# Gate weights by repeating transfers, expert products grouped by tile form, and a fused root on VectorE

## The chip, the cores and the metric

The kernel runs on one core of a Trainium2 chip. The metric is the device time of one execution in microseconds (us). The core has five engines that run their own instruction streams and wait for each other on semaphores: TensorE (PE, matrix products into PSUM), VectorE (DVE), ScalarE (ACT), GpSimd (POOL) and SyncE (SP, which here issues the DMAs).

## The reference

Tokens are looked up in a table (64 columns of it), go through a layer norm and a gated matrix memory (an xLSTM-like recurrence), and then through a transformer block with a mixture of experts. Batch 32, 512 tokens, width 64, all in float32. What matters here is the last part and the norms:

```
flat    = rmsnorm(x, ln2_w)                       # 1 / sqrt per token
probs   = softmax(flat @ router_w.T)              # 8 experts
tp, ti  = top_k(probs, 2);  tp = tp / (sum(tp) + 1e-9)
weights = sum(tp * one_hot(ti, 8))                # the gate weights, 8 per token
for e in range(8):                                # hidden width 170
    hh  = silu(flat @ w1[e].T) * (flat @ w3[e].T)
    out = out + weights[:, e:e+1] * (hh @ w2[e].T)
```

Ahead of it stand two layer norms, the norm of the memory's output and two rms norms; each divides by a root that is worked out per token.

## The kernel before

The 32 batch rows are worked in 16 pairs. A pair is 1024 tokens: in the "transposed" layout it is a tile of 128 partitions (2 batches x 64 columns) by 512 tokens, in the "token" layout 128 partitions by 8 groups of tokens.

The work on a pair is cut into some 130 small **steps**, whose letter is the stage: f (gather of the table rows), g (norm, gates and projections), m (the memory recurrence), q (query and key rotation), b (attention: b6 to b21 are score products with row maxima, b23 to b30 the second score products with the exponentials), a (attention output and residual), e (router and gate weights), x (the gates applied to the experts' input), h, c and d (the experts). The stages are pipelined by software: in one pass a different pair stands in each stage (`SKEW`: f 0, g 1, m 2, q 2, b 3, a 4, e 4, h 4, x, c and d 5 passes late). 21 passes run; the first six and the last five are written out, ten run in a loop.

Within a pass each engine has its own hand-written list of steps: `ORDER` for TensorE (and SP, which picks its own out of it), `READ_ACT`, `READ_DVE` and `READ_POOL`. The PSUM has eight banks; some stages own banks between two steps (`BUSY`), the others get a free one by their place in `ORDER`, and a step first waits until its bank's last reader is through (`before`). Two banks serve the score products: b6 to b21 alternate between two of them, and DVE's maximum (`nm`, L1015) frees one.

Gates: at the end of a pass the eight gate weights per token are worked out on DVE (step e12), split by DVE into three bfloat16 pieces (`wp`), transposed by TensorE and copied by ScalarE to `wT` (e3). In the next pass eight gain steps x0 to x7 multiply `wT` by a selector `sele`, which spreads one expert's weights over 64 partitions in PSUM, and DVE multiplies that by the experts' input `xh` into `xg` (L1133), one of six ring buffers.

Experts: hidden width 170 is 128 + 42, so a pair of experts makes three chunks, two of 128 and a shared one of the two rests; 12 chunks c0 to c11. Chunk j has three products: "up" (w1 by xh, 64 rows of the array, one batch on either half), "h3" (w3 by xg, the same form; for a shared chunk 64 by 64), and "down" (w2 by hh, 64 columns). ScalarE forms the silu of "up", DVE multiplies it with "h3" into hh (L1140). Step c_k runs h3 of chunk k; step d_k runs up of chunk k+1 and down of chunk k-1. The shared chunk is last of its three and is preceded by a product of one column.

Roots: at four places (g, mh, ml, b) DVE makes a first guess of 1/sqrt by integer arithmetic (`rsqrt_guess`, three instructions) and POOL refines it by three Newton rounds of four instructions each (`newton`, L336 to L343). The readers are POOL's products at g3, m14, m17 and a38 and DVE's at m14 and m17.

Each matrix product has a tile form, written in the rows below as rows*columns of the array: 64*128, 128*64, 128*128, 24*64 and so on.

## Time and profile before

| | |
|---|---|
| median of 3 runs | 1609.85 us (1609.79 to 1610.95) |
| profiled execution | 1607.67 us |
| its span | 1605.9 us, mean granted TensorE clock 0.952 |
| busy TensorE | 1414.9 us (88%) |
| busy DVE | 1121.5 us (70%) |
| busy ScalarE | 810.9 us (50%) |
| busy POOL | 668.2 us (42%) |
| HBM | 27.87 MB read, 14.02 MB written, 26 GB/s over the span |

Busy shares are means over the whole span. The kernel has a ramp in which the pipeline fills, 12 full passes of about 89 us, and a drain in which the stages run empty, so a pass is what to look at; the pass used below begins and ends with step b6, at 483.32 and 572.38 us. Instructions that only wait or issue a DMA are not counted as busy.

### The profile page before, as it was taken

What the parts mean: (1) busy time and instruction counts of PE and PEld (TensorE: products, weight loads), DVE (VectorE), ACT (ScalarE), POOL (GpSimd) and SP (SyncE); (2) the same over time, 40 slices, a digit from 0 to 9 for tenths busy, and PEclk for the clock granted to TensorE, in tenths of its full rate; (3) what the DMA queues carried; (4) which work ended last, traced back from release to release, by engine and by line L of the source; (5) the groups of instructions that cost most, each with busy time, mean ns of one, the idle gap of its engine ahead of it and who ended that gap; (6) DMA issues with size and microseconds to landing.
All of it is one profiled execution on the core that took longest, in us unless ns stands there. A gap on an engine that the chain in (4) does not pass through costs nothing.

```text
span 1605.9 us, 27216 instructions
## 1 busy us (share of the span) xinstructions
PE 1414.9 (88%) x8658; PEld 659.0 (41%) x8720; DVE 1121.5 (70%) x2380; ACT 810.9 (50%) x1227; POOL 668.2 (42%) x1245
## 2 busy tenths in 40 slices
PE   0556777999999999999999999999999999999988
PEld 0233353434444444534444444435344444433322
DVE  2326657777777777787777777877777777857454
ACT  0332526465564738374655638283745647363532
POOL 4457374626354453536364444535263424321000
PEclk9756878999999999999999999999999999999989
DMA  4002020202020020302020200202020201111000
GB/s 116 7 7 51 2 51 2 52 9 52 3 52 7 26 31 8 51 8 51 8 48 4 49 8 15 43 8 51 8 51 1 51 2 32 21 30 25 7 7 7
DMA packets 39910, 42.61 MB, mean 27 GB/s; under 512 B 23040, under 2 KB 33664, under 8 KB 38272
## 3 DMA queue, kind: packets, MB, share of 16 engines
q1 hardware_dynamic: 35760, 37.71, 10.2%
q0 software_dynamic: 4096, 4.20, 3.3%
q8 instruction: 31, 0.51, 0.1%
q14 instruction: 23, 0.19, 0.0%
HBM read 27.87 MB, written 14.02 MB: 26 GB/s over the span
## 4 chain that ended last, share of the span: by engine, by line
PE 67%; ACT 13%; DVE 7%; issue 7%; POOL 3%; DMA 1%; SPq 1%; ACTq 0%; DVEq 0%; POOLq 0%
PE psum L408 61%; PE psum L414 4%; ACT pr L766 3%; ACT L800 2%; DVE nm L1015 2%; ACT sl L800 1%; ACT L687 1%; PE psum L492 1%; ACT L692 1%; ACT ab L692 1%; DVE hh L1140 1%; DMA ks<-kscr 1%; DVE hc L977 1%; ACT stT L714 1%; DVE mt L971 1%
## 5 line engine op out<-in xcount | busy, mean ns | idle before, releaser
L800 ACT ACTIVATE sl<-psum 128x1024 f32<-128x1024 f32 x192 | 196.1, 1021 | 282.4 <-PE psum L408 282.1
L1140 DVE TENSOR_TENSOR hh<-psum,sl 128x1024 f32<-128x1024 f32 x192 | 234.2, 1220 | 82.2 <-PE psum L408 52.4
L1015 DVE TENSOR_REDUCE nm<-psum 128x1 f32<-128x384 f32 (+3 forms) x384 | 214.5, 596 | 105.2 <-PE psum L408 104.2
L408 PE MATMUL psum<-xg,w 64*128 64x512 f32 (+2 forms) x1152 | 240.6, 582 | 2.3 <-DVE hh L1140 2.3
L408 PE MATMUL psum<-xh,w 64*128 64x512 f32 x768 | 217.7, 635 | 7.0 <-ACT sl L800 7.0
L408 PE MATMUL psum<-hh,w 128*64 128x512 f32 x768 | 207.0, 625 | 0.4 <-DVE hh L1140 0.4
L766 ACT ACTIVATE pr<-psum 128x512 f32<-128x512 f32 (+1 forms) x352 | 172.1, 563 | 67.1 <-PE psum L408 67.1
L408 PE MATMUL psum<-maskb,identb 128*128 128x128 bf16 x1024 | 198.6, 224 | 5.2 <-issue 2.7
L408 PE MATMUL psum<-qs,ks 128*128 128x256 bf16 (+3 forms) x482 | 115.6, 304 | 29.9 <-ACT pr L766 19.3
L1181 POOL DMA_INDIRECT x<-in_table,idxc x128 | 123.0, 961 | 40.3 <-issue 38.1
L1133 DVE TENSOR_TENSOR xg<-psum,xh 128x512 f32<-128x512 f32 x128 | 86.2, 684 | 75.4 <-PE psum L408 75.4
L1246 POOL TENSOR_TENSOR t<-t 128x512 f32<-128x512 f32 (+1 forms) x32 | 40.4, 1263 | 219.3 <-DVE t L1007 219.0
L408 PE MATMUL psum<-ks,qs 128*128 128x128 bf16 (+3 forms) x480 | 117.9, 306 | 12.7 <-DVE nm L1015 9.2
L408 PE MATMUL psum<-xT,proj 128*128 128x512 f32 x192 | 116.4, 694 | 8.1 <-ACT mn L679 3.3
L336 POOL TENSOR_TENSOR mt<-mt 128x8 f32<-128x8 f32 (+1 forms) x96 | 19.8, 207 | 232.6 <-DVE mt L325 227.6
L408 PEld LDWEIGHTS psum<-maskb,identb 128*128 128x128 bf16 x1024 | 102.5, 100 | 19.5 <-issue 18.6
L408 PEld LDWEIGHTS psum<-xg,w 64*128 64x128 f32 (+1 forms) x1152 | 79.6, 161 | 63.8 <-issue 47.1
L408 PEld LDWEIGHTS psum<-xh,w 64*128 64x128 f32 x768 | 66.2, 186 | 83.3 <-issue 70.3
L408 PEld LDWEIGHTS psum<-qs,ks 128*128 128x128 bf16 x512 | 49.6, 98 | 122.6 <-ACT pr L766 78.6
L408 PE MATMUL psum<-pr,va 128*32 128x512 f32 (+3 forms) x1024 | 96.7, 450 | 0.2 <-ACT pr L766 0.2
L408 PEld LDWEIGHTS psum<-hh,w 128*64 128x64 f32 x768 | 39.8, 136 | 133.6 <-issue 114.8
L408 PEld LDWEIGHTS psum<-ks,qs 128*128 128x128 bf16 x512 | 51.9, 102 | 100.9 <-DVE nm L1015 51.0
(225 smaller groups left out, 2400.1 us busy)
## 6 DMA issues: line engine op xcount, KB each, us to landing
qs<-qscr SPq DMA_DIRECT2D x32, 256.0 KB
qscr<-qp SPq DMA_DIRECT2D x16, 384.0 KB, 2.5
qs<-qscr SPq DMA_DIRECT2D x32, 128.0 KB
out<-ot SPq DMA_DIRECT2D x32, 128.0 KB, 2.0
kscr<-kp SPq DMA_DIRECT2D x16, 192.0 KB, 2.7
ks<-kscr SPq DMA_DIRECT2D x16, 192.0 KB
x<-in_table,idxc POOLq DMA_INDIRECT x128
ks<-kscr SPq DMA_DIRECT2D x16, 128.0 KB
```

The lines of the kernel that those rows point to most:

```text
L336: pool.tensor_tensor(out=tiny[2], in0=tiny[4], in1=tiny[4], op=ALU.mult).then_inc(s[name], 1)
L408: return pe.matmul(out, lhsT, rhs, start=start, stop=stop, **k)
L414: last = pe.transpose(misc[:, t * P:(t + 1) * P], src(t), ident[:, :])
L492: last = pe.transpose(misc[:, (j - lo) * P:(j - lo + 1) * P], dlt[:, j, :], ident[:, :])
L692: act.activation(ab[:, 1:3, :], ab[:, 1:3, :], ACT.Ln, bias=1.0).then_inc(s["gln"], 1)
L766: act.activation(pr[:, q % 2, h:h + m, 0:w], ering[u % 3][:, 0:m * w].rearrange("p (h w) -> p h w", w=w), ACT.Exp).then_inc(s["pexp"], 1)
L800: act.activation(sl[:, u % 2, :, :], h1pair, ACT.Silu).then_inc(s["silu"], 1)
L1015: dve.tensor_reduce(out=nm[:, t, b * NH + h:b * NH + h + m], in_=sring[u % 2][:, 0:m * w].rearrange("p (h w) -> p h w", w=w), axis=AX, op= ...
L1133: tt(out=xg[:, k % RING, :], in0=misc[:, :], in1=xh[:, :], op=ALU.mult).then_inc(s["xg"], 1)
L1140: tt(out=hh[:, k % 2, :, :], in0=h3pair, in1=sl[:, k % 2, :, :], op=ALU.mult).then_inc(s["hh"], 1)
L1181: pool.indirect_dma_start(out=x0[:, g, :], out_offset=None, in_=a["table"], in_offset=bass.IndirectOffsetOnAxis(ap=idxc[:, g:g + 1], axis= ...
L1246: tt(out=qr[0:rows, x, :], in0=t1[0:rows, x, :], in1=t2[0:rows, x, :], op=ALU.add).then_inc(s["qr"], 1)
```

## The change

*Gates.* The float32 gate weights are transposed as they are (four transposes, no split into pieces) and copied to `wT` [16, 512]. SP writes `wT` to scratch memory (`wscr`) and reads it back by 16 transfers a pass, each of which repeats one row of 512 weights over 64 partitions, straight into the ring `xg`. POOL multiplies `xg` by `xh` in place. The gain steps, the selector and its load and DVE's product are gone; the steps x0 to x7 are now SP's and POOL's.

*Roots.* `rsqrt` does guess and three rounds on DVE in 11 instructions, each waiting for the one before it; rounds have three instructions instead of four by fused forms. POOL's `newton` is gone.

*Products by tile form.* Step c_k now runs up of chunk k+1 and then h3 of chunk k, step d_k only down of chunk k-1, and the order lists put steps of like form side by side. The shared chunk is first of its three and the one-column product is gone. The memory products m2 and m3 (and m4 and m5), which use the two row halves of the array, are issued alternately as one step with two banks. Silu of chunk k+1 follows c_k on ScalarE. All four order lists are new, and `BUSY` with them; a new `behind` merges the waits for several banks.

```diff
-        def rsqrt_guess(site, n, tiny):
-            dve.tensor_scalar(out=tiny[2].bitcast(i32), in0=tiny[0].bitcast(i32), scalar1=1, scalar2=None,
-                              op0=ALU.arith_shift_right).then_inc(s[site + "_bits"], 1)
...
-        def newton(site, n, tiny):
...
+        def rsqrt(site, n, tiny):
+            name, v, y, u = site + "_r", tiny[0], tiny[4], tiny[2]
...
+            for r in range(3):
+                dve.wait_ge(s[name], upto(name, n, 3 * r + 2))
+                dve.scalar_tensor_tensor(out=u, in0=y, scalar=-0.5, in1=y, op0=ALU.mult,
+                                         op1=ALU.mult).then_inc(s[name], 1)
+                dve.wait_ge(s[name], upto(name, n, 3 * r + 3))
+                dve.tensor_tensor(out=tiny[3], in0=u, in1=v, op=ALU.mult).then_inc(s[name], 1)
+                dve.wait_ge(s[name], upto(name, n, 3 * r + 4))
+                dve.scalar_tensor_tensor(out=y, in0=tiny[3], scalar=1.5, in1=y, op0=ALU.add,
+                                         op1=ALU.mult).then_inc(s[name], 1)
...
+                    if step == "e3":
+                        sp.wait_ge(s["wT"], upto("wT", n))
...
+                        sp.dma_start(wscr.rearrange("b e t -> (b e) t"), wT[:, :]).then_inc(s["w_out"], 16)
+                    if step[0] == "x":
+                        k = int(step[1:])
+                        if k == 0:
+                            sp.wait_ge(s["w_out"], full("w_out", n))
...
+                        if k >= RING:
+                            sp.wait_ge(s["pe_h3"], upto("pe_h3", n, 3 * ((k - RING) // 2) + 3))
+                        for b in range(2):
+                            sp.dma_start(xg[D * b:D * b + D, k % RING, :],
+                                         wscr[b, k, :].partition_broadcast(D)).then_inc(s[f"wb{k}"], 16)
...
-                    if c == "x":
-                        pe.wait_ge(s["wT"], upto("wT", n))
-                        for b in range(2):
-                            last = mm(misc[D * b:D * b + D, :], sele[0:PIECES * NE, k * D:(k + 1) * D],
-                                      wT[0:PIECES * NE, b, :])
...
+                        if k + 1 < NCH:
+                            up(n, k + 1)
+                        if part:
+                            pe.wait_ge(s["hh"], upto("hh", n, k))
...
-                            mm(h3pair[:, 0, 0:1], w3[0:D, k, :], xg[0:D, (2 * pair) % RING, 0:1])
...
-                        if k + 1 < NCH:
-                            up(n, k + 1)
-                        if k:
-                            down(n, k - 1)
+                        down(n, k - 1)
...
-                        dve.tensor_copy(out=wp[:, :, 0, :], in_=x[13]).then_inc(s["wp"], 1)
...
-                        dve.wait_ge(s["pe_gain"], upto("pe_gain", n, NTH[step]))
-                        tt(out=xg[:, k % RING, :], in0=misc[:, :], in1=xh[:, :], op=ALU.mult).then_inc(s["xg"], 1)
...
+                    if step[0] == "x":
+                        k = int(step[1:])
+                        if k == 0:
+                            pool.wait_ge(s["xh"], upto("xh", n))
+                        pool.wait_ge(s[f"wb{k}"], full(f"wb{k}", n))
+                        tt(out=xg[:, k % RING, :], in0=xg[:, k % RING, :], in1=xh[:, :], op=ALU.mult).then_inc(s["xg"], 1)
```

How the new lists stand on the engines, in the pass after the five that fill the pipeline. Each line is one instruction, or so many alike (x), with its source line, its output and its inputs.

TensorE, where the first chunks of a pass begin; xh,w1 is up, xg,w3 is h3, hh,w2 is down, qT,kT are m2 and m3, ktok,utok are m4 and m5, wT,sele a gain. Before:

```order
L408 MATMUL psum<-xh,w1 128x512 x2
L408 MATMUL psum<-hh,w2 64x512 x2
L408 MATMUL psum<-qT,kT 128x128 x8
L408 MATMUL psum<-xg,w3 128x512 x2
L408 MATMUL psum<-ktok,utok 128x128 x4
L408 MATMUL psum<-wT,sele 64x512 x2
L414 MATMUL psum<-ident,yT 128x128 x4
L408 MATMUL psum<-xg,w3 128x1
L408 MATMUL psum<-xg,w3 64x512 x4
L408 MATMUL psum<-xh,w1 128x512 x2
L408 MATMUL psum<-hh,w2 64x512 x2
```

After:

```order
L432 MATMUL psum<-xh,w1 128x512 x2
L432 MATMUL psum<-xg,w3 64x512 x4
L438 MATMUL psum<-ident,x2 128x128 x4
L432 MATMUL psum<-xh,w1 128x512 x2
L432 MATMUL psum<-xg,w3 128x512 x2
L432 MATMUL psum<-qT,kT 128x128 x8
L432 MATMUL psum<-xh,w1 128x512 x2
L432 MATMUL psum<-xg,w3 128x512 x2
L432 MATMUL psum<-hh,w2 64x512 x4
L432 MATMUL psum<-wo,hnT 128x128 x4
L432 MATMUL psum<-ktok,utok 128x128 x7
```

Gain and one-column product are gone, up and h3 stand together, and two downs stand together.

DVE, in the middle of the pass at step a37 (the norm ahead of the router); nm are the maxima that free the score banks, bt the root's small tiles, hh the expert products. Before:

```order
L1015 TENSOR_REDUCE nm<-psum 128x1 x2
L1133 TENSOR_TENSOR xg<-psum,xh 128x512
L1054 TENSOR_REDUCE bt<-ab 128x8
L1057 TENSOR_SCALAR bt<-bt 128x8
L320 TENSOR_SCALAR bt<-bt 128x8
L322 TENSOR_SCALAR bt<-bt 128x8
L325 TENSOR_SCALAR bt<-bt 128x8
L1140 TENSOR_TENSOR hh<-psum,sl 128x1024
```

After:

```order
L1038 TENSOR_REDUCE nm<-psum 128x1 x2
L1077 TENSOR_REDUCE bt<-ab 128x8
L1080 TENSOR_SCALAR bt<-bt 128x8
L337 TENSOR_SCALAR bt<-bt 128x8
L340 TENSOR_SCALAR bt<-bt 128x8
L344 SCALAR_TENSOR_TENSOR bt<-bt 128x8
L347 TENSOR_TENSOR bt<-bt 128x8
L349 SCALAR_TENSOR_TENSOR bt<-bt 128x8
```

The last three come twice more; the whole refinement now stands on DVE between two maxima.

POOL, where a pass begins; the t1, qp and kp lines are the key and query rotation (b38 to b41), the st lines the root of step g2, xc the norm's product (g3), dlt the memory's (m5). Before:

```order
L1257 TENSOR_TENSOR kp<-t1,kp 64x512
L336 TENSOR_TENSOR st<-st 128x8
L338 TENSOR_TENSOR st<-st 128x8
L340 TENSOR_TENSOR st<-st,half3 128x8
L343 TENSOR_TENSOR st<-st 128x8
```

After:

```order
L1246 TENSOR_TENSOR xg<-xg,xh 128x512 x2
L1256 TENSOR_TENSOR t1<-t2,qp 128x512
L1256 TENSOR_TENSOR t1<-t2,kp 64x512
L1262 TENSOR_TENSOR qp<-t1,qp 128x512
L1262 TENSOR_TENSOR kp<-t1,kp 64x512
L1246 TENSOR_TENSOR xg<-xg,xh 128x512 x2
L1205 TENSOR_TENSOR xc<-xc,st 128x512
L1208 TENSOR_TENSOR dlt<-dlt,wexp 128x896
```

Two gate products stand ahead of the rotation and two behind it, and the root's twelve instructions are gone.

## Rows read from the trace of the kernel before

**Rows 1.** The page's chain of waits: shares of the span by engine.

```profile
PE 67%; ACT 13%; DVE 7%; issue 7%; POOL 3%; DMA 1%; SPq 1%; ACTq 0%; DVEq 0%; POOLq 0%
```

**Rows 2.** Busy time by stretch, whole span: length, busy us (x instructions), clock, DMA.

```profile
0.00:280.70 280.70, 159.75 (x803) 89.84 (x809) 141.28 (x297) 97.57 (x158) 144.81 (x248) 0.76 0.17 34
280.70:1351.20 1070.50, 1021.80 (x6494) 476.09 (x6540) 829.01 (x1776) 609.84 (x925) 485.01 (x916) 1.00 0.14 26
1351.20:1605.90 254.70, 233.31 (x1365) 93.08 (x1371) 151.20 (x307) 103.49 (x146) 38.37 (x83) 0.98 0.09 19
```

**Rows 3.** The same view, one loop pass cut into middle, tail and head.

```profile
483.32:523.30 39.98, 39.31 (x234) 17.50 (x234) 30.48 (x64) 17.59 (x24) 16.81 (x41) 1.00 0.08 6
523.30:548.14 24.84, 21.63 (x173) 10.15 (x172) 20.21 (x45) 20.93 (x36) 9.46 (x13) 1.00 0.04 11
548.14:572.38 24.24, 23.93 (x143) 11.98 (x139) 18.34 (x39) 12.27 (x19) 14.69 (x26) 1.00 0.36 76
sum 89.06, PE 84.87 PEld 39.64 DVE 69.03 ACT 50.80 POOL 40.95; mean PE 28.29 PEld 13.21 DVE 23.01 ACT 16.93 POOL 13.65
```

**Rows 4.** TensorE in order of time: start us, us, engine, line, work [idle before <-releaser].

```profile
549.44 1.13 PE L408 MATMUL psum<-xh,w 64*128 64x512 f32 x4 [0.31 <-ACT sl L800]
550.40 1.02 PE L408 MATMUL psum<-xg,w 64*128 64x512 f32 x4
...
553.56 1.13 PE L408 MATMUL psum<-xh,w 64*128 64x512 f32 x4
554.62 1.08 PE L408 MATMUL psum<-hh,w 128*64 128x512 f32 x4
555.63 1.38 PE L408 MATMUL psum<-qT,kT 64*128 64x128 f32 x13
...
558.68 0.40 PE L408 MATMUL psum<-wT,sele 24*64 24x512 bf16 x2
559.02 0.65 PE L414 MATMUL psum<-ident,yT 128*128 128x128 f32 x4
559.60 1.40 PE L408 MATMUL psum<-xg,w 64*128 64x1 f32 x10
560.93 1.13 PE L408 MATMUL psum<-xh,w 64*128 64x512 f32 x4
```

**Rows 5.** DVE groups, whole span: xcount | busy us, mean ns | idle us.

```profile
L1133 DVE TENSOR_TENSOR xg<-psum,xh 128x512 f32<-128x512 f32 x128 | 86.2, 684 | 75.4 <-PE psum L408 75.4
```

**Rows 6.** DVE in order of time, two linked small instructions.

```profile
505.31 0.17 DVE L959 SCALAR_TENSOR_TENSOR mt<-mt 128x8 f32<-128x8 f32 x1
505.51 0.17 DVE L962 TENSOR_SCALAR mt<-mt 128x8 f32<-128x8 f32 x1
```

**Rows 7.** GpSimd in order of time: first of twelve root instructions, then their reader.

```profile
494.58 0.20 POOL L336 TENSOR_TENSOR bt<-bt 128x8 f32<-128x8 f32 x1 [3.84 <-DVE bt L325]
...
497.93 1.04 POOL L1215 TENSOR_TENSOR pr<-x,bt 128x512 f32<-128x512 f32 x1
```

**Rows 8.** GpSimd groups, whole span: 512-column products.

```profile
L1223 POOL TENSOR_TENSOR ht<-ht,nscale 128x512 f32<-128x512 f32 x16 | 20.3, 1266 | 1.3
```

**Rows 9.** DVE and GpSimd side by side, and all xc subtractions (min/median/max ns).

```profile
543.78 2.17 DVE L917 TENSOR_TENSOR_SCAN ek<-wdec,ek 128x512 f32<-128x512 f32 x1
...
543.61 1.26 POOL L1191 TENSOR_TENSOR wqx<-wexp,qT 128x512 f32<-128x512 f32 x1
...
L860 DVE TENSOR_TENSOR xc<-x,st x16: 691/692/1768, 35.4 to 1263.4; 128x512 f32<-128x512 f32 x16
```

**Rows 10.** ScalarE in order of time, the tail: exponentials and a table load.

```profile
537.29 2.06 ACT L766 ACTIVATE pr<-psum 128x512 f32<-128x512 f32 x4 [1.30 <-PE psum L408]
...
547.07 1.28 ACT L800 ACT_TABLE_LOAD   x1
```

**Rows 11.** The DMA queue in order of time; and the page's row of the output.

```profile
560.53 1.73 SPq L387 DMA_DIRECT2D qs<-qscr  x4
...
out<-ot SPq DMA_DIRECT2D x32, 128.0 KB, 2.0
```

More of the change, by code:

```diff
@@ L220, in tower @@
         for step in TENANTS:
[L221 removed]
+            at = ORDER.index({"m3": "m2", "m5": "m4"}.get(step, step))
             free = [bank for bank in range(8) if not taken(bank, at)]
@@ L629, in program @@
                         pe.wait_ge(s["xh"], upto("xh", n))
-                        for bank in (2, 3):
-                            for name, value in before(step, bank, it, stages):
+                        for name, value in behind(step, (2, 3), it, stages):
                                 pe.wait_ge(s[name], value)
```

254 lines of the change are left out of this document (119 added, 135 removed), and 6 rows, old and new, of the table ORDER.

## The prediction

> **What bounds the kernel now.** I read the chain of waits first: TensorE carries 67% of it, ScalarE 13%, VectorE (DVE) 7%, GpSimd (POOL) 3% [rows 1]. An average of that kind may hide stages with other limits, so I cut the span. The ramp lasts 280.7 us and TensorE is busy for 159.75 of them at a mean granted clock of 0.76; the drain lasts 254.7 us with 233.31 busy; between them lie 1070.5 us at full clock with 1021.8 busy [rows 2], which are 12 full passes of 89.2 us. Then I cut one pass in three [rows 3]. In the middle (16 score steps, the two halves of the recurrence, four to five expert chunks) TensorE is busy 39.31 of 39.98 us. In the head (gates, projections, first chunks) it is 23.93 of 24.24. In the tail (exponentials, last chunks, router) it is only 21.63 of 24.84, while ScalarE is busy for 20.93 and DVE for 20.21: here the chain goes through the exponentials. So TensorE time that is removed comes back whole in head and middle, and hardly in the tail. DVE stands at 69.03 of 89.06 and POOL at 40.95: DVE has 20 us to spare in a pass, but in the middle only 9.5.
>
> **TensorE, per pass.** Five edits, all removals.
> *The gains.* A gain step (two matmuls of the weights with the selector) takes 0.34 us from its start to the next (at 558.68 to 559.02) [rows 4], of which I put 0.20 on the step and the rest on the changes of tile form around it: 8 x 0.20 = 1.6.
> *The dummies.* A shared chunk with its one-column matmul takes 1.33 us from start to start (at 559.60 to 560.93) [rows 4], the same chunk product in another form 0.96 (at 549.44 to 550.40) [rows 4]. I give 0.25 of the 0.37 to the dummy: 4 x 0.25 = 1.0.
> *The memory pairs.* The scores and states of the two batches run one behind the other: 13 records in 1.38 us (at 555.63) [rows 4], 0.106 each and 30 a pass, 3.2 us. An expert product on the two row halves shows 4 records of 512 columns in 0.96, thus 0.06 for 128 columns. Interleaved, 30 x (0.106 - 0.06) = 1.4 at best, nothing at worst; I take 0.9, nearer to the expert rows, since these are the same two row halves.
> *The grouping.* Counted in the order of the loop body, the changes of tile form fall from 77 to 56. An expert product takes 0.96 us when the next is of the same form and 1.06 when it is not (at 553.56 to 554.62) [rows 4]; the gain's remaining 0.14 is the other end. 21 x 0.10 to 0.14 = 2.1 to 2.9; I take 2.9, since most of the changes that go lie between steps as short as the gain.
> *The transposes of the gate weights* become four float32 ones for eight bfloat16 ones: I count nothing; they lie in the tail, where ScalarE's chain covers them.
> Sum 1.6 + 1.0 + 0.9 + 2.9 = 6.4 (ends 4.7 and 6.9), so about 78.5 of busy time for 84.87.
>
> **DVE.** The eight products out of PSUM go: 0.684 each by the group [rows 5], some 0.65 from start to start, 5.2 us. The four splitting instructions of the gate weights go, 1.0. In their place the root is a chain of 11 at four sites. Two linked instructions of this size start 0.20 apart [rows 6], so a chain takes 2.2, and the guess that is there today some 0.4: 4 x 1.8 = 7.2. Net +1.0, about 70 of DVE in a pass. That is little, but it is not spread evenly: three of the four chains now stand in the middle, with more of the memory normalization. There DVE goes from 30.5 to some 37 us.
>
> **POOL and DMA.** The refinement leaves POOL: from its first instruction to its reader's start 3.35 us [rows 7], four times, 13.4. It receives eight products of 512 columns from SBUF: 1.27 each by the nearest group [rows 8], between 1.04 (the reader in rows 7) and 1.7 if they wait for DVE: 10.2, bounds 8.3 and 13.6. POOL ends below 41 us. In front of it stand now x0 and x1 ahead of the rotation products, 2.5 us. Those are waited for by ScalarE's b40, by the scratch round trip of the queries and so by the first score step. Four of those loads are issued from 560.53 in 1.73 us [rows 11], three more behind them, so the last is issued at about 563.6 and in place by 566, while the head ends with b6 at 572.38 [rows 3]: some 6 us hide the delay; without this cover it would be 2.5 us a pass.
> The 16 repeating transfers of a pass take about 0.43 us each to issue, from the same row, 7 us on a queue that is otherwise nearly empty at that place. One of 128 KB should land in about 2.0 us, as the output does [rows 11]; I take 2 to 3. With these durations the gates, written to scratch at the end of one pass, are multiplied some 3.5 us before the first chunk's product reads them: an estimate. That is the cover, and what the trip takes beyond it would be paid in every pass.
>
> **ScalarE and the order.** Silu 0 moves before the end of the exponentials. It is not of their table: a load of 1.28 us [rows 10] stands before it and one after. In the tail, where exponentials of 2.06 us a group [rows 10] set the pace, I expect nothing back. The silu of chunk 1 waits for ScalarE's b40 and thus for POOL: I add 0.5 in the head.
>
> **Sum by stretch.** Head: 24.2, less six gains and one dummy (1.5), the memory pairs (0.9) and five changes (0.7); two projections leave it (1.45) and the attention output's a35 comes in (1.0); with 0.5 for the silu 1 it is 21.2 and with the 0.6 of joints where TensorE waits today, 20.6. Middle: 39.98, less dummies, two gains and most of the changes (3.0), plus 0.45 of the moved steps: 37.5 for TensorE. DVE with 37 in the same stretch, coupled through two score banks, does not fit under it without gaps: 38.9. Tail: 24.8 as today. Together 84.3, and 0.5 for DVE and POOL in each other's way (below): 84.8, that is 4.3 less. 12 passes give 51; the drain, four passes that TensorE bounds (233 of 254.7), 4 x 5 = 20; the ramp, where the root's latency falls from 0.4 + 3.35 to 2.2 at each site and waits set the pace and one load of 256 KB is gone, 5. The sum is 76 on the profiled execution's 1607.67: 1531.6. The median of the shown runs lies 2.2 above that execution: 1534.
>
> **What speaks against it in the trace.** POOL instructions that read SBUF and DVE instructions with two SBUF operands do hold each other up here. The scan ek takes 2.17 us beside POOL's wqx of 1.26, which began 0.17 earlier [rows 9]; it ran for about as long after wqx had ended. The subtraction xc takes 0.691, and 1.768 in its worst case [rows 9]: a price of up to 1.08 for a hit. The Trainium skill has this as a rule ("SBUF — State Buffer", section "Who interferes with whom"): a DVE instruction with two SBUF inputs and a GpSimd one that reads SBUF exclude each other, and the second waits until the first is through. By this rule the new products, 10 us of SBUF reads a pass, each could stop a root chain or a subtraction; the trace agrees for ek and xc. What it makes of the time is rival three.
>
> **Rivals.** *One: TensorE's saving arrives whole.* Then a pass falls by 6.4 to 82.6: 12 x 6.4 + 25 + 5 = 107, 1500 to 1505. For it: TensorE carries two thirds of the chain. Against: the tail, where ScalarE has 20.9 of 24.8.
> *Two: DVE takes it back.* Three chains of 2.2 us stand in the middle before the maxima, which free the two score banks; each chain that stops TensorE costs up to 2.2, together 5 to 6, so the middle is 42 to 43 and the pass 88 to 89. With drain and ramp: 1585 to 1608. For it: 37 of 39 us of DVE there. Against: DVE's idle time behind TensorE's releases. A grouping that saves nothing (2.9 less) would come near it too, at 1570.
> *Three, slower: the lock.* Eight products, each with a neighbour on DVE. At 1.08 a hit the forecast's gain of 4.3 is used up by four hits a pass on the path and the balance turns from the fifth; with seven, a pass costs 7 x 1.08 - 4.3 = 3.3 more than today: 12 x 3.3 = 40 in the passes, less some 8 that drain and ramp keep, about 1640. Against: at most three of the eight stand beside DVE work with two SBUF operands on the path.
>
> **How the numbers follow.** Forecast 0.52 (its own range 1515 to 1560), rival one 0.17, rival two 0.22 (0.04 of it within 0.2% of today, about what a measurement of this kernel can tell from no change), rival three 0.09. Faster 0.52 + 0.17 + 0.18 = 0.87. The range leaves out the slow rival and the upper end of rival two: 1492 to 1592.
>
> **What would show it.** Right: a pass of 84 to 86 us; TensorE at 78 to 79 us of it; expert products 0.96 from start to start nearly everywhere; the tail at about 25; POOL near 38. Rival one: a tail below 23. Rival two: TensorE waiting in the middle, released by the maxima (nm) with a root chain ahead of them on DVE. Rival three: POOL's xg products at 1.7 or more, and small DVE instructions of over 1 us beside them. Wrong in another way: TensorE's first chunk product waiting for xg, that is for the scratch trip.

## The result, and the profile after

The changed kernel takes 1565.03 us (median of 4 runs, 1562.22 to 1570.38) against 1610.4 before: ratio 0.972, 95% interval 0.969 to 0.975, 45 us faster. The prediction was 1534, with a range of 1492 to 1592. The direction and the length of an undisturbed pass came out as forecast; 31 us of the gain are missing. The profiled execution took 1567.04 us, 40.6 less than that of before, where the sum had 76. Of the 35 us between the two, 29 lie in the last four passes.

The page's busy line and its chain of waits, of the changed kernel:

```profile
PE 1334.1 (85%) x8210; PEld 608.5 (39%) x8272; DVE 1106.1 (71%) x2699; ACT 802.6 (51%) x1221; POOL 653.0 (42%) x603
...
PE 47%; DVE 30%; issue 11%; ACT 7%; POOL 2%; DMA 2%; SPq 1%; DVEq 1%; ACTq 0%; POOLq 0%
```

TensorE's part of the chain fell from 67% to 47%, DVE's rose from 7% to 30% [rows 1]. That alone looks as if DVE had become the bound; the experiments below show that for a usual pass it has not.

The span, cut at the same three marks as in [rows 2] (the first transposes of a pass): ramp, 12 full passes, drain. Columns are length, then busy time of TensorE, its weight loads, DVE, ScalarE and POOL, then the granted clock, the busy share of the DMA engines and GB/s:

```profile
0.00:274.47 274.47, 151.23 (x798) 84.57 (x804) 146.46 (x380) 99.50 (x159) 116.47 (x117) 0.79 0.19 40
274.47:1301.57 1027.10, 959.24 (x6160) 438.39 (x6205) 823.16 (x2016) 595.37 (x912) 474.55 (x434) 0.99 0.23 52
1301.57:1565.20 263.63, 223.59 (x1261) 85.57 (x1265) 136.51 (x303) 107.70 (x150) 61.96 (x52) 0.95 0.17 45
```

Against before the ramp is 6.2 shorter, the passes are 43.4 shorter, and the drain is 8.9 **longer**, although TensorE is busy for 10 us less in it.

One pass in the stretches of [rows 3], middle, tail and head:

```profile
636.73:675.18 38.45, 37.13 (x224) 17.33 (x224) 35.02 (x91) 17.68 (x25) 19.07 (x20) 1.00 0.10 8
675.18:701.48 26.30, 22.27 (x162) 9.22 (x165) 18.77 (x42) 20.11 (x37) 9.92 (x8) 1.00 0.23 70
701.48:721.86 20.38, 20.06 (x130) 9.61 (x130) 14.71 (x37) 11.83 (x17) 11.25 (x10) 1.00 0.51 114
sum 85.13, PE 79.46 PEld 36.16 DVE 68.50 ACT 49.62 POOL 40.24; mean PE 26.49 PEld 12.05 DVE 22.83 ACT 16.54 POOL 13.41
```

Middle 38.45 (forecast 38.9), tail 26.30 (24.8), head 20.38 (20.6), pass 85.13 (84.8 with 0.5 for the lock). What TensorE waited for in that pass (line, releaser: us in total, times, longest):

```profile
PE psum L432 <- ACT pr L787: 2.4, 1, 2.4
PE psum L432 <- DVE hh L1146: 1.3, 2, 0.7
...
PE psum L432 <- DVE nm L1038: 0.2, 1, 0.2
```

One wait of 2.4 us for the exponentials in the tail is more than all others together.

### The profile page after: what moved, and what is told of

It is laid out like the page before. It is cut to its first block, busy times and chain, and to the rows that moved or that the text cites. A ratio compares the mean times of both kernels' runs of the same rounds, so it can differ in the third digit from the quotient of the medians.

```text
span 1565.2 us, 25837 instructions
## 1 busy us (share of the span) xinstructions
PE 1334.1 (85%) x8210; PEld 608.5 (39%) x8272; DVE 1106.1 (71%) x2699; ACT 802.6 (51%) x1221; POOL 653.0 (42%) x603
## 4 chain that ended last, share of the span: by engine, by line
PE 47%; DVE 30%; issue 11%; ACT 7%; POOL 2%; DMA 2%; SPq 1%; DVEq 1%; ACTq 0%; POOLq 0%
PE psum L432 42%; DVE nm L1038 6%; DVE hh L1146 4%; PE psum L438 3%; ACT pr L787 3%; PE psum L526 1%; DVE mt L344 1%; DVE mt L347 1%; DVE mext L914 1%; DVE gcum L922 1%; ACT sl L824 1%; DVE mt L349 1%; DVE ls L1105 1%; DVE dlt L962 1%; DMA ks<-kscr 1%
## 5 line engine op out<-in xcount | busy, mean ns | idle before, releaser
L1038 DVE TENSOR_REDUCE nm<-psum 128x1 f32<-128x384 f32 (+3 forms) x384 | 212.9, 595 | 35.6 <-PE psum L432 34.5
L432 PE MATMUL psum<-xg,w 64*64 64x512 f32 (+1 forms) x1024 | 206.1, 613 | 11.3 <-DVE hh L1146 11.1
L432 PE MATMUL psum<-hh,w 128*64 128x512 f32 x768 | 198.6, 616 | 1.6 <-DVE hh L1146 1.6
L1246 POOL TENSOR_TENSOR xg<-xg,xh 128x512 f32<-128x512 f32 x128 | 160.5, 1270 | 69.5 <-DMA xg<-wscr 69.4
L432 PE MATMUL psum<-ks,qs 128*128 128x128 bf16 (+3 forms) x480 | 119.8, 306 | 29.9 <-DMA ks<-kscr 15.6
L1193 POOL TENSOR_TENSOR ek<-eexp,kT 128x512 f32<-128x512 f32 x16 | 20.4, 1276 | 215.0 <-ACT eexp L721 215.0
L432 PEld LDWEIGHTS psum<-maskb,identb 128*128 128x128 bf16 x1024 | 102.3, 100 | 20.1 <-issue 19.2
L432 PEld LDWEIGHTS psum<-xg,w 64*64 64x64 f32 (+1 forms) x1024 | 58.8, 159 | 123.6 <-issue 77.3
L432 PEld LDWEIGHTS psum<-xh,w 64*128 64x128 f32 x768 | 60.3, 187 | 87.5 <-issue 59.9
L1060 DVE RECIPROCAL rden<-psum 128x16 f32<-128x16 f32 x32 | 8.3, 258 | 104.2 <-PE psum L438 104.2
```

Of the source, the lines that this page charges most:

```text
L432: return pe.matmul(out, lhsT, rhs, start=start, stop=stop, **k)
L1038: dve.tensor_reduce(out=nm[:, t, b * NH + h:b * NH + h + m], in_=sring[u % 2][:, 0:m * w].rearrange("p (h w) -> p h w", w=w), axis=AX, op= ...
L1193: tt(out=ek[:, :], in0=eexp[:, :], in1=kT[:, :], op=ALU.mult).then_inc(s["ek"], 1)
L1246: tt(out=xg[:, k % RING, :], in0=xg[:, k % RING, :], in1=xh[:, :], op=ALU.mult).then_inc(s["xg"], 1)
```

## The experiments

All ratios are against the kernel before on the same chip; the "pass" is the distance of two b6 steps (the first score product) in the loop, in the profiled execution; where one number stands, single longer passes (a fall of the clock, or the lock, both below) are left out. "Stretches between chunks" means: from the start of a pair's last hh on DVE to the start of the next pair's first, for the last three pairs. A "chunk loop" goes from a pair's first hh to its last.

| kernel | median us | ratio (95%) | pass | stretches between chunks | last two chunk loops |
|---|---|---|---|---|---|
| before | 1610.4 | | 89.1 | 25.1, 22.6, 16.8 | 38.4, 35.6 |
| changed | 1565.0 | 0.972 (0.969 to 0.975) | 85.1 | 29.0, 26.2, 20.5 | 37.0, 35.0 |
| no trip | 1558.5 | 0.968 (0.966 to 0.970) | 85.0 | 32.0, 26.0, 13.9 | 37.0, 35.2 |
| no product | 1559.2 | 0.969 (0.968 to 0.971) | 85.0 | 29.3, 26.4, 20.2 | 37.0, 35.3 |
| memory products serial | 1574.5 | 0.979 (0.977 to 0.980) | 87.0 to 88.1 | 29.9, 26.0, 20.0 | 37.0, 35.5 |
| root, one round | 1548.4 | 0.961 (0.959 to 0.963) | 85.3 | 29.2, 26.1, 20.9 | 36.1, 35.3 |
| root on POOL | 1609.6 | 1.002 (1.000 to 1.003) | 88.8 | 27.7, 26.1, 19.6 | 36.4, 35.0 |
| root on POOL, m14 later | 1609.6 | 1.000 (0.999 to 1.002) | 88.0 to 89.1 | 27.7, 27.3, 20.1 | 36.4, 35.0 |
| before, root on DVE | 1699.2 | 1.055 (1.053 to 1.058) | 95.1 to 98.0 | 24.7, 22.6, 15.6 | 40.3, 35.6 |
| downs apart in the drain | 1566.9 | 0.972 (0.969 to 0.975) | 85.1 | 30.3, 27.3, 20.0 | 35.7, 33.5 |
| silu 0 last | 1544.2 | 0.959 (0.957 to 0.961) | 83.9 | 28.5, 25.7, 19.8 | 37.2, 35.1 |
| four edits, direct transfers | 1779.6 | 1.106 (1.104 to 1.108) | 99.7 to 101.6 | 32.2, 30.1, 27.0 | 36.5, 33.2 |
| silu 0 last, last two passes | 1536.5 | 0.956 (0.954 to 0.958) | 83.9 | 28.4, 25.9, 18.7 | 35.2, 33.3 |

### Where the drain went: the trip through scratch

The drain before the last pair's chunks, in order of time, as the changed kernel ran it: transposes of the gate weights, the copy, the write, the repeating transfers, the products, up and h3, first hh (start us, us, engine, line, work, idle before it and its releaser):

```profile
1508.31 0.94 PE L627 MATMUL psum<-ident,lg 128*16 128x128 f32 x4 [2.62 <-DVE lg L1137]
1509.29 0.59 ACT L815 ACTIVATE wT<-psum 16x512 f32<-16x512 f32 x1 [4.01 <-PE psum L627]
1509.90 0.33 SPq L405 DMA_DIRECT2D wscr<-wT  x1
1511.95 18.13 SPq L416 DMA_DIRECT2D xg<-wscr  x16
1516.26 7.38 POOL L1246 TENSOR_TENSOR xg<-xg,xh 128x512 f32<-128x512 f32 x6 [27.26 <-DMA xg<-wscr]
1518.99 2.08 PE L432 MATMUL psum<-xh,w 64*128 64x512 f32 x4 [8.89 <-POOL xg L1246]
1522.74 1.23 DVE L1146 TENSOR_TENSOR hh<-psum,sl 128x1024 f32<-128x1024 f32 x1 [8.70 <-PE psum L432]
```

From the transposes to the first hh 14.4 us. The kernel before needed 8.0 for it (its transposes, its product at DVE, its first hh):

```profile
1554.71 1.01 PE L603 MATMUL psum<-identb,wp 128*24 128x128 bf16 x8 [4.64 <-DVE wp L1123]
...
1558.44 0.69 DVE L1133 TENSOR_TENSOR xg<-psum,xh 128x512 f32<-128x512 f32 x1 [3.54 <-PE psum L408]
...
1562.68 1.22 DVE L1140 TENSOR_TENSOR hh<-psum,sl 128x1024 f32<-128x1024 f32 x1 [3.55 <-PE psum L408]
```

**No trip.** The scratch write and the transfers go, POOL multiplies xh by itself once wT is there (the gates are left out of the result).

```diff
-                        sp.dma_start(wscr.rearrange("b e t -> (b e) t"), wT[:, :]).then_inc(s["w_out"], 16)
...
-                            sp.dma_start(xg[D * b:D * b + D, k % RING, :],
-                                         wscr[b, k, :].partition_broadcast(D)).then_inc(s[f"wb{k}"], 16)
...
+                        if k == 0:
+                            pool.wait_ge(s["wT"], upto("wT", n))
+                        tt(out=xg[:, k % RING, :], in0=xh[:, :], in1=xh[:, :], op=ALU.mult).then_inc(s["xg"], 1)
```

> The changed kernel without the write of the gate weights to scratch and without the 16 repeating transfers: POOL multiplies xh by itself into xg, still after ScalarE's copy to wT, so the gates are left out of the result. Theory (the drain gave back what the passes won, because the trip through scratch and POOL lies open between two pairs' chunks): in the drain the stretch from a pair's last hh to the next pair's first falls by about 6 us, from 29.0, 26.2 and 20.4 to about 23, 20 and 14; the full passes stay at 85.1; the time falls by 15 to 20 us to about 1547. Rival (clock and root chains on DVE, not the trip, hold the drain): these stretches stay within 1.5 us and the time within 5 us of 1565.

The last stretch fell by 6.6 us, from 20.5 to 13.9, below that of before. The other two did not fall (32.0, at a granted clock of 0.84 where the changed kernel had 0.96, and 26.0), and the time fell by 6.5, not by 15 to 20. So the trip lies open once, before the last pair, where no other pair's work stands beside it; my theory held for one of the three stretches. In the two stretches before it the changed kernel's TensorE never waits for xg. The exponentials of a later pair still run there, and TensorE waits for them longer than it did before, at a lower clock. The second of these stretches before the change and after it, columns as above, and TensorE's wait in it:

```profile
1484.90:1507.50 22.60, 20.18 (x170) 8.84 (x172) 8.40 (x31) 16.78 (x31) 0.00 (x0) 1.00 0.05 12
...
PE psum L408 <- ACT pr L766: 1.1, 4, 0.5
...
1439.10:1465.30 26.20, 21.69 (x168) 8.80 (x167) 8.14 (x33) 18.60 (x31) 7.46 (x6) 0.93 0.25 73
...
PE psum L432 <- ACT pr L787: 3.1, 3, 2.4
```

In the first of them this wait is 3.3 us against 0.7, and the clock 0.96 against 1.00. That wait alone is not the cause: with silu 0 last (below) it is 1.0 and 0.9 in the two stretches, and they are only 0.5 shorter. The full passes stayed at 85.0, so there the trip is hidden, as predicted.

**Downs apart in the drain.** In the last four passes each down follows its chunk's up and h3.

```diff
+        DRAIN = [y for x in ORDER if x[0] != "d" for y in (x, "d" + x[1:])
+                 if y == x or (x[0] == "c" and y in ORDER)]
...
-                for step in [x for x in ORDER if x[0] in stages]:
+                for step in [x for x in (ORDER if type(it) is not int or it <= NP else DRAIN) if x[0] in stages]:
```

> The changed kernel, in which the last four passes (it 17 to 20) issue each down right behind its chunk's up and h3 again, instead of two downs side by side; the full passes are the same. Theory (in the drain the grouped products leave TensorE waiting for hh, about 3.4 us in the last pass's chunk loop): the chunk loops of 47.2, 37.0 and 35.0 us fall by 1.5 to 2.5 each, the time by 4 to 8 us. Rival (the loops are bounded by TensorE's work or the clock): more changes of form make them longer, by 0.5 to 1 each.

The last two chunk loops fell by 1.3 and 1.5 us, the low end of what was expected of them: with two downs side by side TensorE waits for hh between chunks there. But in the two passes before, where other stages still run, the loops grew, from 55.1 to 60.3 and from 47.1 to 49.1, where a fall was expected of the second. The time stayed (1566.9): by the profiles it is 6.0 longer from the 15th b6 to the end, and a ramp that is 7.2 shorter hides that. The clock was lower as well between the 15th and the 16th b6 (0.90 against 0.96), so how much of the growth is the order's is not shown. That the grouping loses time is shown only where chunks stand alone.

**Direct transfers, with three other edits.** The repeating transfers read wT in SBUF and not scratch. Beside it silu 0 moves (next part), and in the last four passes downs stand apart and up is issued ahead of the wait for the gates.

```diff
-                                         wscr[b, k, :].partition_broadcast(D)).then_inc(s[f"wb{k}"], 16)
+                                         wT[NE * b + k:NE * b + k + 1, :].unsqueeze(1).to_broadcast([1, D, T])).then_inc(s[f"wb{k}"], 16)
```

> Four edits to the changed kernel together: silu 0 behind the exponentials, downs behind each chunk in the last four passes, in those passes up of the next chunk ahead of the wait for the gates, and the repeating transfers read the gate weights from SBUF directly instead of from scratch. Theory: full passes as with silu 0 alone (83.5 to 84.2); the last stretch from a pair's last hh to the next pair's first falls from 20.4 by 3 to 4 us; chunk loops of the drain by 1.5 to 2.5 each; 1530 to 1545. Rival (the repeating transfers from SBUF are slower than from scratch, or the drain hangs on attention): within 3 us of silu 0 alone.

The opposite came out: 1779.6 us, 215 slower than the changed kernel. The page's row of these transfers (128 KB each, us from issue to landing) and TensorE's waits in one pass:

```profile
xg<-wT SPq DMA_DIRECT2D x256, 128.0 KB, 9.1
...
PE psum L429 <- DMA ks<-kscr: 13.6, 2, 7.1
PE psum L429 <- POOL xg L1247: 6.8, 1, 6.8
```

From one SBUF partition a transfer lands after 9.1 us, from scratch memory after 3.2, and its issue on SP takes 2.21 us instead of 0.60 (medians). In the full passes the only other edit is silu 0, which alone gives 83.9, so the 16 to 18 us a pass are the transfers'. And it is not the gates alone that come late: TensorE waits longest for the keys' loads. These stand behind twelve of the sixteen transfers on the same queue, which take 25.73 us to issue in one pass and 7.48 in one of the changed kernel, and the rotation that makes the keys stands on POOL behind the first two products. The loads themselves land after 5.5 us in both kernels. The trip through scratch, which I had taken for the slow part, is the fast way.

### What the tail and the clock cost

**Silu 0 last.** ScalarE's silu 0 moves behind the last exponentials.

```diff
-            "g18 c9 m15 g17 e0 b22 c10 g10 e1 e7 g19 q0 b23 c22 b24 g12 e3 b25 g14 b26 b27 b28 h0 b29 b30 b31").split()
+            "g18 c9 m15 g17 e0 b22 c10 g10 e1 e7 g19 q0 b23 c22 b24 g12 e3 b25 g14 b26 b27 b28 b29 b30 h0 b31").split()
```

> The changed kernel with ScalarE's silu 0 (step h0) behind the last exponentials (b30) instead of between b28 and b29, which saves one of its two table loads in the tail. Theory (the tail hangs on ScalarE: TensorE waits 2.39 us there for the exponentials): that wait falls to about 1.1, the pass from 85.1 to 83.5 to 84.2, and the time by 15 to 25 us to 1540 to 1550. Rival (silu 0 is needed early, and the next pass's first chunk then waits for it): the wait moves into the head, the pass stays at 85 within 0.4 and the time at 1565 within 5.

The pass falls to 83.9, the time to 1544.2, 21 below the changed kernel. One pass of this kernel, cut like the one above, and its waits:

```profile
714.20:752.62 38.42, 37.27 (x227) 17.37 (x225) 35.02 (x91) 17.67 (x25) 19.06 (x20) 1.00 0.08 8
752.62:777.00 24.38, 22.68 (x165) 9.30 (x166) 18.74 (x42) 17.45 (x33) 8.73 (x8) 1.00 0.19 60
777.00:798.10 21.10, 19.94 (x130) 9.54 (x130) 14.67 (x37) 11.97 (x18) 12.38 (x11) 1.00 0.56 129
...
PE psum L432 <- ACT va L769: 1.2, 1, 1.2
PE psum L432 <- DVE hh L1146: 1.1, 2, 0.6
```

The tail is 1.9 shorter and the wait for the exponentials is gone; the head pays 0.7 of it back, with a wait of 1.2 for ScalarE's va. ScalarE is busy 2.5 us less in the pass, two table loads of 1.28 (one was expected to go). This is also what my sum had missed in the changed kernel: silu 0 between the exponentials had made the tail 26.30 and not 24.8.

There is a second gain in it. After the tail's wait of 2.39 us the changed kernel's clock falls in some passes. Two such moments, at 785 without and at 870 with a fall (same columns as above, two stretches of 2 us each):

```profile
785.00:787.00 2.00, 1.25 (x19) 0.66 (x20) 0.00 (x0) 1.45 (x4) 0.92 (x1) 1.00 0.68 192
787.00:789.00 2.00, 2.00 (x21) 2.00 (x20) 0.74 (x5) 1.61 (x4) 1.31 (x2) 1.00 0.01 4
...
870.00:872.00 2.00, 1.36 (x16) 0.54 (x16) 0.00 (x0) 1.08 (x3) 1.09 (x1) 0.53 0.62 206
872.00:874.00 2.00, 2.00 (x15) 1.92 (x12) 0.00 (x0) 1.78 (x4) 0.55 (x1) 0.62 0.02 6
```

The granted clock is 0.53 to 0.62 over some 3 us, so mostly the lower of the two levels (1.2 of 2.4 GHz); the first transposes then take 1.12 us instead of 0.65, and the pass 86.1 instead of 85.1:

```profile
721.90:807.00 85.10, 79.39 (x515) 36.13 (x517) 68.40 (x169) 49.61 (x76) 40.16 (x38) 1.00 0.24 53
807.00:893.10 86.10, 80.68 (x515) 37.09 (x517) 68.49 (x169) 49.61 (x76) 40.27 (x38) 0.98 0.23 52
```

With silu 0 last, where no wait of that length stands in the tail, no full pass shows a fall. In the last kernel below, which has the same full passes, two of the twelve do (0.98 over the pass), and the longest wait in these two is 1.3 us. So a fall doesn't need the long wait, and what decides it stays open.

**Memory products serial.** m2 and m3, and m4 and m5, are issued one batch after the other again.

```diff
-                        for t in range(NT):
-                            for b in range(2):
+                        for b in range(2):
+                            for t in range(NT):
```

> The changed kernel with m2 and m3, and m4 and m5, issued one batch after the other again; nothing else moves. My sum put 0.9 us a pass on the interleaving (ends 0 and 1.4): 16 passes x 0.9 = 14 us slower, 1579 (1565 to 1587). A rival that sees these products hidden under waits of other engines expects 1565 within 3.

9.5 us slower, inside the bounds, below the 14. By the trace the 16 records of m2 and m3 take 0.89 us interleaved (709.14 to 710.03 in the changed kernel) and 1.44 serial, and the 14 of m4 and m5 save some 0.3, so the pair of edits is worth about 0.9 a pass, as the sum had it. The passes of the profiled execution rose by 2 to 3: every one of them also shows a clock of 0.96 to 0.98, and that execution took 1585.8 us, 11 more than the median.

### Is DVE the bound now?

**One round of refinement** instead of three (the roots are then only roughly right).

```diff
-            for r in range(3):
+            for r in range(1):
```

> The changed kernel with one round of refinement at each root instead of three, which leaves six of the eleven chained instructions out (the roots are then only roughly right): DVE loses 4 x 1.2 us in a pass. Theory (TensorE bounds the passes): the pass falls by at most 0.7, the time by 5 to 15 us with the ramp's shorter latency, 1550 to 1560. Rival (DVE bounds the middle): the pass falls by 2 us or more, the time to 1530 or less.

DVE is busy 64.3 us of a pass and not 68.4, and the pass stays, at 85.3. What went (16.7 us by the medians, 18 by the profiles, a little more than the 5 to 15 expected) went from the ends: the third b6 stands at 286.4 instead of 295.6, 9.2 earlier (the first b6 4.4), and there are some 5 us less behind the 15th; of the 3.6 between them 2.6 are one pass, 88.5 us in the changed kernel and 85.9 here (its cause is told under the next experiment).

```profile
627.20:712.50 85.30, 80.34 (x516) 37.61 (x518) 64.31 (x145) 49.50 (x76) 40.28 (x38) 0.98 0.24 52
```

The stretch from b21 to b23 was 1.0 shorter in it, but every pass fell to 0.98 of the clock and paid it back behind b23. A fall cost 1.0 in the changed kernel, so at full clock the pass would be some 1 us shorter, an estimate. The 2 us or more of the rival did not come: DVE does not bound the passes of the changed kernel, but that its chains cost nothing is not shown; they may cost about 1 us a pass.

**No product.** POOL's eight products go, and the multiplication by xh with them.

```diff
-        READ_POOL = ("x0 x1 b38 b39 b40 b41 x2 x3 g3 m5 x4 b42 x5 f0 a38 x6 x7 m14 m17 g15 q2 q4 g16").split()
+        READ_POOL = ("b38 b39 b40 b41 g3 m5 b42 f0 a38 m14 m17 g15 q2 q4 g16").split()
```

> The changed kernel without POOL's eight products: the repeated gate weights go into the experts as they are, so the multiplication by xh is left out. POOL loses 10.2 us a pass of instructions that read SBUF. Theory (the lock between POOL and DVE costs nothing on the path of a usual pass): the pass stays at 85.1 within 0.3; the last stretch before the last pair's chunks falls by 2.5; 1555 to 1564. Rival (the lock holds DVE up): the pass falls by 1 us or more, the time below 1550.

The pass is 85.0 with 10 us less on POOL: the lock between POOL and DVE, my third rival, costs a usual pass nothing. It is there in each of the 12 full passes all the same: one step of the recurrence (L962), 0.35 us by the median, takes 1.24 beside a product of POOL, off TensorE's path. In the changed kernel, then without the products (min/median/max ns):

```profile
L962 DVE SCALAR_TENSOR_TENSOR dlt<-dlt,wexp x96: 341/352/1244, 80.0 to 1328.9; 128x128 f32<-128x128 f32 x96
...
L963 DVE SCALAR_TENSOR_TENSOR dlt<-dlt,wexp x96: 339/352/353, 81.3 to 1320.5; 128x128 f32<-128x128 f32 x96
```

In one pass of the changed kernel the lock did cost time: a small DVE instruction of the recurrence, which otherwise takes 0.16, stood still beside two products, and a maximum and TensorE behind it (DVE, POOL, TensorE, each in order of time):

```profile
1081.65 2.33 DVE L970 TENSOR_SCALAR mt<-mt 128x8 f32<-128x8 f32 x1
...
1071.98 0.95 POOL L1187 DMA_INDIRECT x<-in_table,idxc  x1 [4.08 <-issue]
1073.23 0.94 POOL L1187 DMA_INDIRECT x<-in_table,idxc  x1 [0.30 <-issue]
...
1081.43 2.51 POOL L1246 TENSOR_TENSOR xg<-xg,xh 128x512 f32<-128x512 f32 x2
...
1085.10 0.34 PE L432 MATMUL psum<-ks,qs 128*128 128x384 bf16 x1 [0.93 <-DVE nm L1038]
```

That pass took 88.5 us between its b6 and the next; its clock fell once as well (0.98). One of POOL's gathers had begun after 4.08 us of idle time (0.30 between the others), so the last two products came late and met this step. In "silu 0 last" and in the last experiment below the same step is hit once as well (2.36 us), in one pass of 16, which takes 86.1 at full clock where the others take 83.9; without the products its longest is 0.16 and the same pass takes 84.9. With one round the hit is 1.93 us and the pass 85.9 instead of 85.3. So the lock costs 0.6 to some 2 us in an execution, not in a pass. The Trainium skill's rule ("SBUF — State Buffer", section "Who interferes with whom") is that a DVE instruction in a two-port mode, which tensor_scalar can enter, and a GpSimd instruction shut each other out for the whole of an instruction, and that one with two SBUF inputs contends with a GpSimd instruction that reads SBUF. The trace agrees: 2.33 us is a wait through both products.

The last stretch before the last pair's chunks did not fall by the 2.5 us expected (20.2 after 20.5): TensorE waits 7.2 us there for the transfers themselves, where it waited 8.9 for the products, and its transposes wait 3.6 for their input instead of 2.6.

### What the roots on DVE are worth

**Root on POOL.** The changed kernel with the guess on DVE and the twelve instructions on POOL, in front of their readers.

```diff
-        READ_POOL = ("x0 x1 b38 b39 b40 b41 x2 x3 g3 m5 x4 b42 x5 f0 a38 x6 x7 m14 m17 g15 q2 q4 g16").split()
+        READ_POOL = ("x0 x1 b38 b39 b40 b41 x2 x3 g2 g3 m5 x4 b42 x5 f0 a37 a38 x6 x7 m13 m14 m16 m17 g15 q2 q4 g16").split()
```

> The changed kernel with the roots as before: three guess instructions on DVE and twelve on POOL, inserted in POOL's list right before their readers. It gives DVE 4 x 1.8 us of a pass back and puts 4 x 3.35 on POOL. Theory (TensorE bounds the full passes, DVE only comes near): the pass stays between 84.5 and 86.5; the ramp is 5 to 9 us longer; 1565 to 1585. Rival (the root chains on DVE hold the score steps): the pass falls by 2 to 5 us, to 80 to 83, and the time to 1510 to 1540.

Neither came true: 1609.6, no faster than the kernel before, and 3.7 us a pass slower than the changed kernel, with DVE idle for longer. DVE's rows at the memory's root, and TensorE's next score product:

```profile
766.72 0.17 DVE L342 TENSOR_SCALAR mt<-mt 128x8 int32<-128x8 int32 x1
770.34 0.17 DVE L1001 TENSOR_TENSOR mt<-mt 128x8 f32<-128x8 f32 x1 [3.45 <-POOL mt L360]
770.43 2.07 DVE L1048 TENSOR_REDUCE nm<-psum 128x1 f32<-128x384 f32 x4
...
771.05 0.34 PE L442 MATMUL psum<-ks,qs 128*128 128x384 bf16 x1 [2.33 <-DVE nm L1048]
```

DVE's list has the root's reader (m14, L1001) right behind the root. DVE waits 3.45 us for POOL there, four maxima are queued behind it, and TensorE waits 2.33 for the first of them.

**Root on POOL, m14 later.** As the last, with DVE's m14 behind two maxima and a chunk.

```diff
-            "b14 b15 m12 b16 b17 c7 m13 m14 b18 b19 c8 b20 m15 b21 b43 c9 m16 c10 g6 e2 m17 c11 e8 e11 e12 "
+            "b14 b15 m12 b16 b17 c7 m13 b18 b19 c8 m14 b20 m15 b21 b43 c9 m16 c10 g6 e2 m17 c11 e8 e11 e12 "
```

> The changed kernel with the root refinement on POOL (as in the run before with that edit), and DVE's reader of the memory root, m14, moved from right behind m13 to behind two maxima and a chunk product (b18, b19, c8). Theory (the 2.33 us that TensorE waited for a maximum came from DVE's list, where m14 waited 3.45 us for POOL with maxima queued behind it): that wait goes, the pass falls from 88.8 to 86 to 87 and the time from 1609 to 1570 to 1590. Rival (POOL's refinement itself is too slow for this order): the wait turns up further on and the pass stays at 88.8 within 0.7.

The rival holds: the score steps fell back to 29.6 us, and the wait turned up behind them, 2.2 us before the router's transposes and 1.2 before hn. The pass is 88.0 to 89.1. Neither of the two places tried for m14 keeps the gain with the root on POOL; others were not tried.

**Before, root on DVE.** The kernel before with the eleven instructions on DVE, in its own order.

```diff
-        READ_POOL = ("b38 b39 b40 b41 g2 g3 m5 f0 b42 a37 a38 m13 m14 m16 m17 q2 g15 q4 g16").split()
+        READ_POOL = ("b38 b39 b40 b41 g3 m5 f0 b42 a38 m14 m17 q2 g15 q4 g16").split()
...
-                        rsqrt_guess("mh", n, mh_tiny)
+                        rsqrt("mh", n, mh_tiny)
```

> The kernel before, with the root's 11 chained instructions on DVE at the same four places and without POOL's refinement; nothing else changes. Theory (before, TensorE bounds the passes, and the short root is worth nothing by itself there): the pass stays at 89.1 within 0.6, the ramp is 5 to 9 us shorter, the time 1598 to 1606. Rival (the fused root is what made the change faster): the pass falls by 2 us or more, the time below 1580. A third case, DVE overloaded by 7 us more: the pass rises above 90.

The third case, and by far more than I had allowed: 1699.2, 5.5% slower, 95 to 98 us a pass. From the middle of one pass, DVE's last instruction of the norm's root and the chunk product behind it, and TensorE's wait for that:

```profile
804.85 0.17 DVE L332 SCALAR_TENSOR_TENSOR bt<-bt 128x8 f32<-128x8 f32 x1
805.04 1.22 DVE L1130 TENSOR_TENSOR hh<-psum,sl 128x1024 f32<-128x1024 f32 x1
...
806.32 1.13 PE L398 MATMUL psum<-xg,w 64*128 64x512 f32 x4 [0.99 <-DVE hh L1130]
```

This is close to my rival two, in the old order: chains on DVE in front of products and maxima that TensorE needs, and DVE at 74.85 us of a 95.1 us pass with the eight xg products still on it. TensorE waits 3.9 us for DVE in this pass (1.2 of it for hh, 0.9 for the maxima) and 0.3 before; most of the rest of the 6 us is its own busy time, 87.6 for 84.9, at a clock of 0.98. So the part of the change that looks like a gain by itself is a loss of 89 us alone; in the new order, with the gates' products off DVE, the same chains cost a pass about 1 us at most. Which of the two makes room for them, the order or the missing products, was not tried apart.

### A version that is faster still

**Silu 0 last, and the last two passes.** Silu 0 behind the exponentials, as above; in it 19 and 20 downs apart (the DRAIN of above) and up ahead of the wait for the gates.

```diff
-                for step in [x for x in ORDER if x[0] in stages]:
+                for step in [x for x in (ORDER if type(it) is not int or it <= NP + 2 else DRAIN) if x[0] in stages]:
...
+                        early = type(it) is int and it > NP + 2
+                        if early and k + 1 < NCH:
+                            up(n, k + 1)
```

> Silu 0 behind the exponentials, and in the last two passes alone (it 19 and 20) each down behind its chunk and up of the next chunk ahead of the wait for the gates; transfers through scratch as in the changed kernel. Theory: the full passes as with silu 0 alone (83.9), the chunk loops of the last two passes 1.5 us shorter each, the last stretch between two pairs 1 to 2 us shorter: 1538 to 1542 against 1544 for silu 0 alone. Rival (only the clock and the router's chain count there): 1544 within 1.5.

1536.5 us, ratio 0.956 (0.954 to 0.958), the fastest of all, 29 below the changed kernel and a little below the 1538 to 1542 expected. Its ramp and its drain:

```profile
0.00:265.68 265.68, 145.16 (x804) 79.04 (x804) 146.40 (x380) 96.41 (x157) 114.62 (x116) 0.81 0.21 41
...
1277.68:1534.40 256.72, 224.44 (x1269) 84.47 (x1265) 136.31 (x303) 103.33 (x147) 63.65 (x54) 0.95 0.19 48
```

The drain is 6.9 shorter than the changed kernel's and still 2.0 longer than that of before. The last two loops gave 2.0 and 1.8 against silu 0 alone, the last stretch 1.1. The ramp is 7 shorter than with silu 0 alone by its profile, but its code is the same there: its granted clock was higher (0.87 and 0.94 in the two passes ahead of the third b6, against 0.83 and 0.84). Of the 8 us between the two medians, some 5 are the edits'; that the rest is the clock of the ramp is what the two profiles suggest, not shown by more runs.

## Why the prediction was right, and where 31 us stayed

**TensorE, per pass.** Forecast 6.4 less, 78.5 busy; measured 79.46, 5.4 less. The memory pairs gave about 0.9, as in the sum, and the changes of tile form fell from 77 to 56 in the trace, as counted. Gains, dummies and grouping were not taken apart: a version without the grouping alone wasn't tried, so its 2.9 stays an estimate, and the 1.0 that is missing may be in any of the three.

**DVE and POOL.** Forecast about 70 and below 41 a pass; measured 68.5 and 40.24. DVE in the middle was put at 37 and was 35.02. The "near 38" among the signs was too low for POOL: the 13.4 us taken off it were the root's time from first instruction to reader, not its busy time; with the root back on POOL it is busy for 50.18, 9.9 more.

**Sum by stretch.** Head 20.6 against 20.38, middle 38.9 against 38.45: right in size; the single terms in them were not taken apart. The tail is the term that was mis-sized: "as today", 24.8, measured 26.30, for silu 0 and its two table loads stood in the exponentials' way. I had named them and counted them as covered. The 0.5 for the lock was not there. That the pass came out at 85.1 for 84.8 is in part luck: 1.5 too little in the tail is met by 0.2, 0.45 and 0.5 too much elsewhere. The clock falls after the tail's wait and the one lock hit made four of the twelve passes 0.9 to 3.4 longer (86.2, 86.1, 88.5, 86.0), so the passes gave 43 and not 51.

**The drain is the step that failed.** "Four passes that TensorE bounds, 4 x 5 = 20" read the busy share (233 of 254.7) as a bound. The drain came out 8.9 longer, 29 of the 35 us by which the profiled execution missed the sum; the passes missed by 8, and the ramp gave 1 more than forecast. The drain adds up so: the three stretches between its loops grew by 3.9, 3.6 and 3.7, its four loops shrank by 1.3, 1.9, 1.4 and 0.6, and its first hh stands 3.0 further behind the cut. My reading is that the pass is no longer balanced there: work that the new order moved out of the chunk loop lies in the stretch between loops, and the loops themselves shrink little, since grouped products wait for hh when nothing else stands between them (1.3 and 1.5 us of the last two, by downs apart). The trip through scratch is 6.6 of the last stretch, which the runs show. Of the first two stretches this is shown: the trip is not it, TensorE waits 2.6 and 2.0 longer for the exponentials in them, its clock is 0.96 and 0.93 for 1.00, and taking most of that wait away gives back only 0.5 each. That it is the order's balance is argued from the full passes, where the same stretch grew by 2.5 and the loop shrank by 6.5; the cause of their 7.5 us stays open.

**The trip.** I had costed it in the loop, with a cover of some 3.5 us, and it was covered there. I had not asked what covers it when the neighbours are gone, though the prediction named that wait as what would make it wrong: it is the 8.89 before the up product above. A transfer landed after 3.2 us, where I had 2 to 3, and took 0.60 to issue for 0.43.

**The ramp** gave 6.2 for 5. That a shorter root shortens it is shown by the first b6: it stands at 150.1 before, at 142.5 in the changed kernel, at 148.3 and 149.8 with the root back on POOL, at 138.1 with one round, and at 141.4 to 143.5 in all other kernels of the new order. Behind it the clock makes the ramps differ by 7 us (below), more than the term itself, so that 6.2 came out near 5 is in part luck.

**Rivals.** One (all of TensorE's saving) failed at the tail, as argued. Two (DVE takes it back) is wrong for this kernel, but for the 1 us or so that one round left open, and right for its root alone in the old order. Three (the lock) costs nothing in a usual pass, though its sign, a DVE instruction of over 1 us beside a product, is in every full pass. The time lies 5 us above the forecast's own range (1515 to 1560) and short of rival two's, by the drain, which no rival had.

## What to carry to other kernels

A new dependency that a steady loop hides has to be costed a second time for the first and last passes, where the work that hid it is absent; a high busy share there is no proof that the engine bounds them. Parts of a change that come with a new hand-written order may each be a loss without it: the root on DVE alone cost 5.5%, and taking it out of the new order lost the whole gain. When an engine's function tables must be changed in the middle of the work that sets the pace, look for a place behind that work: moving one step gave another 21 us here, on top of the change's 45.

## What the runs showed of the hardware

- A repeating transfer of 128 KB that reads one SBUF partition landed after 9.1 us and took 2.21 to issue, from scratch memory 3.2 and 0.60, with the same shape of destination. The loads queued behind it were issued later for it; their own 5.5 us from issue to landing stayed.
- One wait of 2.39 us of TensorE was followed in some passes, not in others, by about 3 us at the lower clock, which cost about 1.0 us a pass. With one step on ScalarE moved, which removed the wait, one profile shows no fall in its 12 full passes and another shows two.
- One GpSimd product beside it made a DVE instruction of 0.35 us take 1.24 in every full pass, at no cost to the pass; two made one of 0.16 take 2.33 once, and that cost some 2 us.
- Kernels that run the same code in the ramp differ there by 7 us: the third b6 stands at 295.6 in the changed kernel and at 288.4 with downs apart, at a granted clock of 0.83 and 0.87 in the two passes before it in the one, 0.87 and 0.91 in the other, while the first b6 stands at 142.5 and 142.4. This is the size of the scatter of these times, and differences below some 5 us are not read from single profiles here:

```profile
214.10:295.60 81.50, 67.79 (x418) 36.15 (x421) 58.76 (x160) 44.50 (x70) 35.20 (x34) 0.87 0.23 53
...
211.70:288.40 76.70, 64.47 (x422) 33.22 (x423) 58.76 (x160) 44.51 (x70) 35.48 (x35) 0.91 0.25 56
```
